# Transposed and permuted inputs in place of on-chip transposes, in a two-layer cross-attention kernel

**Trace summary.** One profiled execution on the slowest core, in us unless ns is written; L12 is line 12 of the kernel. 1 busy time (PEld: TensorE's weight loads), 2 busy tenths in 40 slices (PEclk: granted clock), 3 DMA queues, 4 the chain that ended last, 5 costly groups with the idle time before them and its releaser, 6 DMA issues.

```text
span 511.3 us, 6047 instructions
## 1 busy us (share of the span) xinstructions
PE 389.9 (76%) x2302; PEld 273.1 (53%) x2302; DVE 251.0 (49%) x518; ACT 124.9 (24%) x305; POOL 26.9 (5%) x51
## 2 busy tenths in 40 slices
PE   3669727848579548876889798695878986987897
PEld 2455614535337422654556484583535775745786
DVE  2555637626328713574445456193543533822451
ACT  1120310511322404211435220010445100351120
POOL 5410000000000100000000010000000000000000
PEclk9768969988879959887899999595999998999999
DMA  8950350261101010043000001054000110000000
GB/s 248 371 202 1 75 118 10 58 122 69 51 19 46 20 43 1 0 115 87 3 1 2 39 10 38 25 121 102 1 3 8 42 48 34 2 2 0 22 0 21
DMA packets 22355, 27.84 MB, mean 54 GB/s; under 512 B 1936, under 2 KB 18288, under 8 KB 21744
## 3 DMA queue, kind: packets, MB, share of 16 engines
q1 hardware_dynamic: 21336, 26.42, 17.7%
q10 hardware_dynamic: 992, 1.05, 0.6%
HBM read 21.50 MB, written 5.77 MB: 53 GB/s over the span
## 4 chain that ended last, share of the span: by engine, by line
PE 55%; DVE 13%; DMA 12%; ACT 8%; issue 8%; SPq 3%; POOL 0%; ACTq 0%; DVEq 0%
PE bank L949 51%; DMA Qs<-scratch_cq 7%; ACT probs L659 6%; DVE negmax L854 2%; SPq L456 2%; DMA Qs<-nm_parts 2%; PE bank L997 2%; PE bank L1189 2%; DMA scratch_cq<-parts_cq 2%; DMA const<-in_const 1%; DVE spin L758 1%; DVE H L918 1%; DVE H L922 1%; DVE heads L875 1%; PE bank L1129 1%
## 5 line engine op out<-in xcount | busy, mean ns | idle before, releaser
L854 DVE TENSOR_REDUCE negmax<-bank 128x2 f32<-128x512 f32 (+1 forms) x112 | 74.4, 686 | 64.2 <-PE bank L949 63.0
L949 PE MATMUL bank<-Ks,Qs 72*128 72x256 bf16 (+2 forms) x256 | 44.8, 287 | 50.5 <-issue 24.8
L659 ACT ACTIVATE probs<-bank 128x512 f32<-128x512 f32 x112 | 62.0, 595 | 81.1 <-PE bank L949 80.5
L949 PEld LDWEIGHTS bank<-Ks,Qs 96*128 96x128 bf16 (+1 forms) x256 | 24.4, 108 | 68.2 <-issue 41.2
L949 PE MATMUL bank<-Qs,Ks 74*128 74x256 bf16 (+2 forms) x256 | 43.3, 271 | 16.2 <-ACT probs L659 13.8
L949 PE MATMUL bank<-TV,w_up 128*128 128x256 f32 (+1 forms) x192 | 51.6, 421 | 1.5 <-DVE TL L822 1.5
L949 PE MATMUL bank<-TL,w_up 128*128 128x256 f32 (+1 forms) x192 | 45.2, 382 | 0.0
L949 PEld LDWEIGHTS bank<-TV,w_up 128*128 128x128 f32 (+1 forms) x192 | 38.0, 205 | 10.6 <-issue 3.0
L949 PEld LDWEIGHTS bank<-Qs,Ks 74*128 74x128 bf16 (+1 forms) x256 | 19.0, 101 | 39.1 <-ACT probs L659 29.6
L875 DVE COPY heads<-bank 128x256 f32<-128x256 f32 x32 | 13.4, 423 | 53.8 <-PE bank L949 53.6
L949 PE MATMUL bank<-w_down,H 128*128 128x256 f32 (+1 forms) x176 | 39.2, 380 | 0.0
(11 more groups left out here) (134 smaller groups left out, 467.6 us busy)
## 6 DMA issues: line engine op xcount, KB each, us to landing
Ks<-scratch_ck SPq DMA_DIRECT2D x4, 576.0 KB
Qs<-scratch_cq SPq DMA_DIRECT2D x12, 192.0 KB
scratch_q<-parts_q SPq DMA_DIRECT2D x8, 192.0 KB, 2.2
scratch_k<-parts_k SPq DMA_DIRECT2D x8, 192.0 KB, 2.2
Qs<-scratch_q SPq DMA_DIRECT2D x8, 192.0 KB
Ks<-scratch_k SPq DMA_DIRECT2D x8, 192.0 KB
X<-in_x SPq DMA_DIRECT2D x4, 256.0 KB, 7.0
Qs<-scratch_q SPq DMA_DIRECT2D x8, 128.0 KB
```

The source lines that it names most:

```text
L659: nc.scalar.activation(probs[:, no % RING, :], bank[2 + no % 2][:], ACT.Exp).then_inc(e_ready[layer].sem, 1)
L854: dve.tensor_reduce(negmax[:, b % 2, tile, first:first + n], bank[bank_of[f"scores{layer}", b, u][0]][:].rearrange("p (h k) -> p h k", h=n ...
L949: return nc.tensor.matmul(out, lhsT, rhs, start=start, stop=stop, **kw)
```

**Starting point.**

| | before |
|---|---|
| time, median of 3 runs (lowest to highest) | 509.91 us (509.85 to 512.6) |
| span of the profiled execution | 511.3 us |
| TensorE matmul busy | 389.9 us (76%), 2302 instructions |
| TensorE weight loads busy | 273.1 us |
| VectorE busy | 251.0 us (49%), 518 instructions |
| ScalarE busy | 124.9 us (24%), 305 instructions |
| GpSimd busy | 26.9 us (5%) |
| chain that ended last, by engine | PE 55%, DVE 13%, DMA 12%, ACT 8%, issue 8% |
| read from DRAM, written | 21.50 MB, 5.77 MB |
| DMA, 0 to 15 us | 270 GB/s, share 0.86 |
| DMA, 15 to 30 us | 372 GB/s, share 1.07 |
| DMA, 30 to 60 us | 43 GB/s, share 0.14 |

**Computes.**

```python
# layer 0
memory_proj = einsum('bme,de->bmd', memory, W_mem)
attn = softmax(einsum('bnd,bmd->bnm', x, memory_proj) / sqrt(D))
memory_context = einsum('bnm,bmd->bnd', attn, memory_proj)
gate = sigmoid(einsum('bnf,df->bnd', concat([x, memory_context]), W_gate) + b_gate)
x = rmsnorm(x + gate * memory_context, norm_w)
# layer 1
h = rms_norm(x, ln_in_w)
q, k, v = split(where(vm, h @ v_qkv, h @ l_qkv))        # 16 heads of 16
q, k = apply_rotary(q, k, position_ids, l)
ctx = sdpa(q, k, v, causal=True)
x = x + where(vm, ctx @ v_dense, ctx @ l_dense)
cq = rms_norm(x, ln_post_cross_w) @ cq_w                # 16 heads of 8
ck, cv = split(memory @ ckv_w)
x = x + sdpa(cq, ck, cv, causal=False) @ cdense_w
mi = rms_norm(x, ln_post_attn_w)
v_out = (silu(mi @ v_gate) * (mi @ v_up)) @ v_down      # width 688; l_out alike
x = x + where(vm, v_out, l_out)
```

**Patch.** The host also gives x and the memory transposed (`xT`, `ctxT`), the gate and memory weights transposed, and two weights with their columns permuted. The originals of x and memory are still loaded. The stages `xT`, `memT` and `prep`, their copies, and the two permuting copies on GpSimd go. All batches' transposed inputs have tiles of their own; `UT` goes from three buffers to two. The order of the loads is another. The value tiles are packed (17 or 9 columns per head); a value matmul still takes 32 columns, which now reach into the next heads, and the output rows past the head's own are not used. The list scheduler runs on the tables without these stages, its other numbers being the same.

```diff
-    ("xT", 0.0), ("memT", 0.45), ("xT.out", 0.65), ("memT.out", 0.85), ("y", 1.2), ("y.out", 2.3),
+    ("y", 1.2), ("y.out", 2.3),
...
-PREP = (("prep", 4.0), ("prep.out", 7.3), ("product", 8.4), ("product.out", 9.6), ("masks", 10.3), ("positions", 15.9),
+PREP = (("product", 8.4), ("product.out", 9.6), ("masks", 10.3), ("positions", 15.9),
...
-TAKES = {"ckv": 2, "gate": 2, "unhead0": 2, "unhead1": 2, "prep": 3}
+TAKES = {"ckv": 2, "gate": 2, "unhead0": 2, "unhead1": 2}
...
-          ("xT.out", 3, "cq"), ("y.out", 1, "s0"), ("s0.exp", 3, "miT"), ("memT.out", 2, "ckv"),
-          ("memT.out", 2, "s0"), ("pT.out", 3, "hidden"),
+          ("ciT.out", 2, "cq"), ("y.out", 1, "s0"), ("s0.exp", 3, "miT"), ("pT.out", 3, "hidden"),
...
-        V = two("V", [P, NT, NH, VW])
+        V = two("V", [P, NT, NH * (HD + 1) + VW - HD - 1])
...
-            sp.dma_start(X[:, 0], x_d[0]).then_inc(x_loaded[0].sem, 16)
-            sp.dma_start(ident, t["const"][:, C_ID:C_ID + P]).then_inc(ident_loaded.sem, 16)
-            sp.dma_start(w_mem[:], t["L0_xattn_W_mem"].rearrange("(c p) e -> p c e", p=P)).then_inc(wmem_loaded.sem, 16)
-            sp.dma_start(mem[:, 0], ctx_d[0]).then_inc(mem_loaded[0].sem, 16)
-            sp.dma_start(const[:, C_MQ:], t["const"][:, C_MQ:]).then_inc(c_loaded.sem, 16)
+            load(XT[:, 0], t["xT"][0], xT_loaded[0])
+            load(w_mem[:], t["L0_xattn_W_mem"].rearrange("(c p) e -> p c e", p=P), wmem_loaded)
+            load(memT[:, 0], t["ctxT"][0], memT_loaded[0])
+            load(ident, t["const"][:, C_ID:C_ID + P], ident_loaded)
+            load(mem[:, 0], ctx_d[0], mem_loaded[0])
+            load(const[:, C_MQ:], t["const"][:, C_MQ:], c_loaded)
+            load(X[:, 0], x_d[0], x_loaded[0])
...
-            load(cq_loaded_w, t["L1_xattn_cq_w"].rearrange("(c p) e -> p c e", p=P), cq_loaded)
+            load(XT[:, 1], t["xT"][1], xT_loaded[1])
+            load(memT[:, 1], t["ctxT"][1], memT_loaded[1])
+            load(mem[:, 1], ctx_d[1], mem_loaded[1])
+            load(X[:, 1], x_d[1], x_loaded[1])
+            load(cq_w[:], t["cq_w"], cq_loaded)
...
-            pool.wait_ge(ckv_loaded.sem, 2 * 16)
-            pool.tensor_copy(ck_w[:].rearrange("p (d h) -> p h d", h=NH), ck_loaded_w.rearrange("p (h d) -> p h d", h=NH))\
-                .then_inc(ck_turned.sem, 1)
             for v in (Vc[0], V[0], Vc[1], V[1]):
                 pool.memset(v[:], 0.0).then_inc(pool_consts.sem, 1)
...
-            load(w_gate, t["L0_xattn_W_gate"].rearrange("(c p) f -> p c f", p=P), gate_loaded)
-            load(ck_loaded_w, t["L1_xattn_ckv_w"][:, 0:C], ckv_loaded)
+            load(w_gatemT, t["w_gateT"][:, DC:2 * DC, :], gatem_loaded)
+            load(w_gateT[:], t["w_gateT"][:, 0:DC, :], gate_loaded)
+            load(w_memT[:], t["w_memT"], memT_w_loaded)
+            load(ck_w[:], t["ck_w"], ckv_loaded)
...
-                for h in range(2):
-                    for c in range(DC):
-                        for r in range(DC):
-                            nc.tensor.transpose(bank[banks[h]][:, D * c + P * r:D * c + P * r + P],
-                                                w_gate[:, r, D * h + P * c:D * h + P * c + P], ident)
                 for c in range(DC):
-                    last = nc.tensor.transpose(bank[banks[2]][:, P * c:P * c + P], w_mem[:, c, :], ident)
-                last.then_inc(prep_psum.sem, 1)
...
-            def xT(b, _):
-                wait(x_loaded[b], 0, 16)
-                transposed(claim(bank_of["xT", b, 0][0], xT_ready, b), X[:, b], D, xT_psum)
...
-            def memT_(b, _):
-                wait(mem_loaded[b], 0, 16)
-                transposed(claim(bank_of["memT", b, 0][0], memT_ready, b), mem[:, b], C, memT_psum)
...
-                    last = mm(out[:, 0:S], w_mem[:, c, :], UT[b % 3][:, c, :], c == 0, c == DC - 1)
+                    last = mm(out[:, 0:S], w_mem[:, c, :], XT[:, b, c, :], c == 0, c == DC - 1)
...
-                        last = mm(o, w[:, k, 4 * hg + j, :], rhs, k == 0, k == 1, skip_group_check=True)
+                        at = ((HD, CHD)[layer] + 1) * (4 * hg + j)
+                        last = mm(o, w[:, k, at:at + VW], rhs, k == 0, k == 1, skip_group_check=True)
```

More of the change, by code:

```diff
@@ L117 @@
          "rows0": -1.5, "rows1": -0.1}
-PREP = (("prep", 4.0), ("prep.out", 7.3), ("product", 8.4), ("product.out", 9.6), ("masks", 10.3), ("positions", 15.9),
+PREP = (("product", 8.4), ("product.out", 9.6), ("masks", 10.3), ("positions", 15.9),
         ("trig", 18.8), ("trig.out", 20.9))
-TENSOR = {"xT": 0.43, "memT": 0.21, "y": 0.85, "ckv": 0.85, "s0": 0.85, "pT": 0.43, "am": 0.85, "gate": 3.4, "nT": 0.43,
+TENSOR = {"y": 0.85, "ckv": 0.85, "s0": 0.85, "pT": 0.43, "am": 0.85, "gate": 3.4, "nT": 0.43,
           "qk0": 3.4, "qk1": 3.4, "v": 3.4, "split.q": 0.43, "split.k": 0.43, "scores0": 0.36, "rows0": 0.2, "attend0": 2.0,
@@ L124 @@
           "attend1": 2.7, "unhead1": 0.86, "cctxT": 0.21, "cdense": 0.85, "miT": 0.43, "hidden": 1.7, "down0": 4.7,
-          "down1": 4.7, "prep": 1.7, "product": 0.8, "trig": 0.3}
-VECTOR = {"memT.out": 0.4, "ck.rest": 1.0, "s0.max": 0.8, "s0.norm": 0.8, "am.out": 0.4, "gate.bias": 0.8, "gate.add": 2.2,
+          "down1": 4.7, "product": 0.8, "trig": 0.3}
+VECTOR = {"ck.rest": 1.0, "s0.max": 0.8, "s0.norm": 0.8, "am.out": 0.4, "gate.bias": 0.8, "gate.add": 2.2,
           "scale0": 0.8, "scale1": 0.8, "nT.out": 1.3, "rotate0": 2.0, "rotate1": 2.0, "split.q.rest": 1.8,
@@ L130 @@
           "attend1.out": 0.4, "unhead1.out": 1.4, "cdense.out": 0.6, "scale3": 0.8, "miT.out": 1.3, "hidden.out": 0.9,
-          "down0.out": 0.4, "down1.out": 0.4, "prep.out": 1.2, "product.out": 0.4, "masks": 2.5, "positions": 1.8}
+          "down0.out": 0.4, "down1.out": 0.4, "product.out": 0.4, "masks": 2.5, "positions": 1.8}
 LAST_READ = {"ckv": "ck.rest", "s0": "s0.exp", "gate": "gate.add", "qk0": "rotate0", "qk1": "rotate1",
              "split.q": "split.q.rest", "split.k": "split.k.rest", "cq": "cq.rest",
-             **{k: k + ".out" for k in ("xT", "memT", "y", "pT", "am", "nT", "v", "scores0", "scores1", "rows0", "rows1",
+             **{k: k + ".out" for k in ("y", "pT", "am", "nT", "v", "scores0", "scores1", "rows0", "rows1",
                                         "attend0", "attend1", "unhead0", "unhead1", "ctxT", "dense", "ciT", "cctxT",
-                                        "cdense", "miT", "hidden", "down0", "down1", "trig")},
-             "prep": "product.out"}
-TAKES = {"ckv": 2, "gate": 2, "unhead0": 2, "unhead1": 2, "prep": 3}
+                                        "cdense", "miT", "hidden", "down0", "down1", "trig", "product")}}
+TAKES = {"ckv": 2, "gate": 2, "unhead0": 2, "unhead1": 2}
 SHARED = (("hidden", 1, "down1"), ("rotate0", 1, "split.k"), ("split.q.first", 1, "write.q"), ("split.k.first", 1, "stack0"),
@@ L261, in build @@
         mem = sb("mem", [P, BATCH, NT, C])
+        XT = sb("XT", [P, BATCH, DC, S])
+        memT = sb("memT", [P, BATCH, S])
         vm = sb("vm", [P, BATCH, S], BF16)
@@ L267, in two, with heads_of @@
             return [sb(f"{name}{g}", shape, dt) for g in range(2)]
-        memT = two("memT", [P, S])
         Qs = two("Qs", [P, NH, S], BF16)
         Ks = two("Ks", [P, NH, S], BF16)
-        V = two("V", [P, NT, NH, VW])
-        Vc = two("Vc", [P, NT, NH, VW])
-        UT = [sb(f"UT{g}", [P, DC, S]) for g in range(3)]
+        V = two("V", [P, NT, NH * (HD + 1) + VW - HD - 1])
+        Vc = two("Vc", [P, NT, NH * (CHD + 1) + VW - CHD - 1])
+        def heads_of(v, w):
+            return v[:, :, 0:NH * (w + 1)].rearrange("p n (h w) -> p n h w", h=NH)
+        UT = two("UT", [P, DC, S])
         normed = [sb(f"normed{g}", [P, NT, D]) for g in range(3)]
@@ L301, in build @@
         posi = tanh[:, 0, :].bitcast(I32)
-        w_gate = H[:, 0:2 * DC, :].rearrange("p (c h) d -> p c (h d)", c=DC)
-        cq_loaded_w = H[:, 2 * DC, :].rearrange("p (c e) -> p c e", c=DC)
-        ck_loaded_w = H[:, 2 * DC + 1, 0:C]
+        w_gatemT = H[:, 0:DC, :]
         bank = [stack.enter_context(nc.psum_tensor(f"bank{j}", [P, 512], F32)) for j in range(8)]
@@ L322, in build @@
         c_loaded, pos_loaded, mask_loaded = Signal("c_loaded"), Signal("pos_loaded"), Signal("mask_loaded")
-        gate_loaded, vec_loaded = Signal("gate_loaded"), Signal("vec_loaded")
+        gate_loaded, gatem_loaded, memT_w_loaded, vec_loaded = (
+            Signal(n) for n in ("gate_loaded", "gatem_loaded", "memT_w_loaded", "vec_loaded"))
         late_vec_loaded = Signal("late_vec_loaded")
@@ L327, in build @@
         bconst_ready, pool_consts, eps_ready = Signal("bconst_ready"), Signal("pool_consts"), Signal("eps_ready")
-        cq_loaded, ckv_loaded, ck_turned, cq_turned = (Signal(n) for n in ("cq_loaded", "ckv_loaded", "ck_turned", "cq_turned"))
+        cq_loaded, ckv_loaded = (Signal(n) for n in ("cq_loaded", "ckv_loaded"))
         masks_ready, onehot_ready = Signal("masks_ready"), Signal("onehot_ready")
```

(106 more changed lines are left out.)

8 lines of the change are left out of this document (removed).

**Predicted.** The prediction took batch 0's chain of waits to bound the first 40 us and mostly TensorE work, only 76% busy, to bound the rest. Sum: 510 - 6 (head) - 3.5 (later transposes) = 500.5 us, range 492 to 509.

**After the run.** New time over old: 1.015, so slower.

| | before | after |
|---|---|---|
| time, median of 4 runs (lowest to highest) | 510.84 us (509.85 to 512.6) | 520.01 us (515.47 to 523.82) |
| ratio | | 1.015, 95% interval 1.0087 to 1.0212 |
| span of the profiled execution | 511.3 us | 519.1 us |
| TensorE matmul busy | 389.9 us, 2302 instructions | 384.1 us, 2268 instructions |
| granted TensorE clock, mean | 0.896 | 0.885 |

The account below looks back on a forecast made before the run.

Parts of the forecast that it names:

- the head: Batch 0's first 40 us, running almost alone: removed transposes, an earlier memset and no weight copies save 6 us.
- strongest way to the other side: Whole kernel: the recomputed static order interleaves worse, leaves a stack transfer of the 8.69 us kind uncovered, giving 516 us.
- slower: Whole kernel: the outcome that the change makes it slower, chance 0.07.
- the later transposes: Later batches lose 12 x and 6 memory transposes, 6.2 us of TensorE, a quarter idle: 3.5 us counted.
- the first projection: Batch 0's start: it begins at 5.5 instead of 8.74 us, 3.2 off, of which perhaps 2.5 survives.
- the normalization: Batch 0's two normalizations, spread over 3.07 us behind GpSimd's memset, should take under 1: 2.5 us off.
- VectorE's last copy of transposed weights: Batch 0's start: VectorE's weight-transpose copies, 19.19 to 20.8 us, delayed the product and memory context: about 1 us off.
- Value tiles: Value matmuls: they keep 32 columns per matmul, so packing the tiles changes nothing.
- Loads: Start of the kernel: some 1.7 MB more loads take 5 to 6 us, before the stack transfers need the queues.

**Why the prediction was wrong.**

The prediction was 500.5 us: 6 us less in the head (batch 0's first stages, which run almost alone) and 3.5 us less later. The kernel took 520.01 us against 510.84.

**Main cause.** The change altered the input of the list scheduler, and the new static order costs more than the removed work gives. With everything of the change kept and only the old order of the stages put back, and with it that order's PSUM banks, the kernel took 503.97 us, 0.9877 of the time before (0.9782 to 0.9973). With the new order in the kernel before, it took 534.36 us, part of which is due to where the transposes were put back. So the order costs about 2.8% in the changed kernel (1.015 / 0.9877), 14 to 16 us, and the rest of the change gives 1.2%. What the banks alone do was not tried. The extra loads, the packed value tiles and the two-buffer `UT` are inside the faster kernel. Besides the stages one more number of the scheduler's tables changed, the rule for `UT`'s buffers, three to two; run again with three, the scheduler puts out the same list, so it is the removed stages that reorder it.

**The step that failed.** The sum priced each stage removed as if all others kept their places: it put the new order at nothing, and the runs put it at 14 to 16 us. That the order would be worse stood in the prediction only as the strongest way to the other side, with 516 us; the chance of "slower" was set at 0.07. It took one uncovered stack transfer of 8.69 us for the cost; what lay uncovered was batch 1's self-attention keys (8.35 us) and copies of row maxima (6.43 and 5.04 us). With the old order the sum nearly comes out, 9.5 us forecast and 7 us measured by the medians (510.92 to 503.97), but by two errors that cancel: the head gave more than 6 us and the later transposes nothing, as told below. The diff said outright that the scheduler runs again on shortened tables, and the trace before showed TensorE waiting 4 to 10 us at each stack transfer: a kernel in which the place of a few stages is worth as much as all the transposes.

**How the order loses.** In the new list batch 1's head stands earlier (its gate ran 13.6 us earlier than before), and its first score tiles stand between batch 0's attention units. From SyncE's issue of batch 1's key write to the score matmul's start it took 14.5 us (89.25 to 103.75), and 15.2 us (90.61 to 105.80) with the old order: the transfer is no slower. But in the old order TensorE worked through batch 0's attention in the meantime, and its heads were transposed at 98.78 us, in the new order at 117.78. The scheduler's table lets 7.0 us pass from `stack0` (37.0) to `scores0` (44.0), half of what the traces show. The old list was made with the same 7.0 us, so the number alone does not make a bad list. It matters for the new one: run on the changed kernel's tables with all offsets from `scores0` on 7.0 us later, the scheduler puts one of batch 1's score tiles between batch 0's attention units instead of four. No run shows what that list would take. Between the two traces with equal work the span differs by 17.5 us (519.1 and 501.6): 10.5 us more TensorE idle time (135.0 and 124.5, span less busy) and 7.0 us more busy time (384.1 and 377.1) for the same 2268 matmuls. Of the waits over 2 us there are 92.5 and 76.4 us.

The second part, 7.0 us, goes with the clock (0.885 and 0.908 over the whole span). The windows of both traces, first the changed kernel, then the same kernel in the old order (window, us, busy and count of PE, PEld, DVE, ACT, POOL, granted clock, DMA share, GB/s):

```profile
90.00:98.00 8.00, 2.90 (x13) 1.43 (x13) 2.70 (x6) 2.15 (x4) 0.00 (x0) 0.50 0.74 156
98.00:111.00 13.00, 6.17 (x41) 3.21 (x42) 1.81 (x3) 1.79 (x3) 0.00 (x0) 0.56 0.25 72
111.00:118.00 7.00, 5.74 (x76) 3.14 (x74) 2.62 (x5) 3.37 (x6) 0.00 (x0) 1.00 0.05 9
```

```profile
90.00:98.00 8.00, 6.66 (x92) 4.00 (x84) 2.61 (x7) 4.30 (x9) 0.00 (x0) 1.00 0.61 142
98.00:111.00 13.00, 5.75 (x33) 4.43 (x34) 5.91 (x12) 0.00 (x0) 0.00 (x0) 0.74 0.43 97
```

In the waits the granted clock fell to 0.50, which is the lower level of 1.2 GHz, and the first matmuls behind them ran at it: in the new order in all of 90 to 98 us and most of 98 to 111, behind waits of 4.45 and 8.35 us, in the old one in part of 98 to 111, behind one of 5.93 us. The Trainium skill, "TensorE: Matmul & The Clock Gate", section "What's actually happening", says that there are two levels, the lower one after idling; the trace agrees (0.50 and 1.00). But the 7.0 us are not the order's alone. The kernel with the old order up to batch 2's gate had as little idle time as the one with all of it (123.4 and 124.5 us), and yet its clock was 0.889 and TensorE was busy for 385.2 us, more than in the new order. Up to batch 0's heads, where these two kernels have the same stages in the same order, TensorE was busy for 66.8 and 64.0 us. So some microseconds of clock come and go between traces, and the two traces do not say how the 14 to 16 us divide between waiting and clock.

**No single stretch.** I had thought at first that the four misplaced tiles around 92 to 111 us were the loss. Moving them behind batch 0's attention, and batch 1's stack transfers with them, gave 518.71 us, nothing that can be told from 520.01. Keeping the old order up to batch 0's self-attention gave 514.04 us, up to batch 2's gate 509.7 us, throughout 503.97 us; the loss before and the loss behind batch 0's self-attention are each just clear of the intervals. Nor does it help to reorder the queue: two pairs of small copies of row maxima issued ahead of the large transfers made the kernel slower, 529.11 us, as they held back the transfer that TensorE was waiting for (8.35 us became 14.05).

**The head: right in kind, too small.** Forecast 6 us, measured 9.05 us at the end of the first gate (31.11 to 22.06 us). Its parts: the first projection 3.0 us earlier (8.74 to 5.73); the normalization 2.5 us shorter (3.07 to 0.62), no longer held by GpSimd's memset; 1.3 us up to the gate's start (25.16 to 18.34, 6.8 in all), of which 0.74 us had been TensorE's wait for VectorE's last copy of transposed weights, forecast at 1; and 2.2 us that I had not counted, the gate itself, 5.95 against 3.72 us for the same 16 matmuls, as the windows over exactly that gate show, first before, then after:

```profile
25.16:31.11 5.95, 5.95 (x16) 4.55 (x16) 2.62 (x4) 0.42 (x1) 0.00 (x0) 0.62 1.06 383
```

```profile
18.34:22.06 3.72, 3.72 (x16) 2.96 (x16) 2.62 (x4) 0.42 (x1) 0.00 (x0) 1.00 1.05 345
```

The granted clock over the gate was 0.62 and 1.00. These 2.2 us are no sure saving of the change, as they come and go with the clock: in the trace of the changed kernel with the old order up to batch 2's gate, which keeps the change's gain in the head, the same gate took 5.76 us at a clock of 0.64. Without them the head gave 6.8 us for the 6 forecast.

On the memset: of the two normalizations of before the first started at 16.08 us and took 2.40 us, the second followed at 18.40 us, just after the memset had ended (11.16 + 7.17 = 18.33); after, the memset ended at 10.40 us, before the 0.62 us pair. The kernel before with the new order has the converse: it kept the late memset (until 18.19 us), but the pair came only at 19.51 us, and took 0.62 us. The Trainium skill, "SBUF — State Buffer", section "SBUF: two separate sides", says that VectorE and GpSimd share a port pair as an exclusive lock, which VectorE needs only for some kinds of operation (among them those in a two-port mode), and that the loser fully blocks; the trace agrees.

**The later transposes: 3.5 us forecast, about nothing measured.** With the old order the trace is 9.6 us ahead of before at batch 0's heads (108.37 and 98.78) and 9.6 us ahead at the last down stage (498.91 and 489.27). These are two single traces. By them the 6.2 us of TensorE work removed later gave nothing, and most of it turned into waiting: TensorE's eight long waits for stack transfers sum to 49.0 us before and to 52.9 us in the old order without the transposes, 3.9 us more. That the transposes lay ahead of waits that a transfer ends is the reading of it; it was not tried apart.

**What held.** Value tiles: matmuls on them take 379 ns in the median before and after. Loads: the added 1.7 MB did not hold up the first stack transfer (TensorE waited 9.76 us for batch 0's keys before, 9.48 us with the loads and the old order), and the kernel that has them and the old order is the fastest here.

**What to carry to other kernels.**

Where a build-time scheduler fixes the order, removing stages is two changes: the work, and a new order. Measure them apart by striking the stages from the old list first; here that is 504 against 520 us. Compare the new list's costs for long transfers with the trace before trusting it (here 7.0 against 14.5 us); that a corrected cost gives a faster list was not tried. Do not count work that stands in front of a wait for a transfer.

**What the runs showed that was not expected.**

- A mended queue can hurt: two pairs of small copies ahead of a large transfer cost 9 us (529.11 against 520.01): the issuing engine, which waits in order, wrote batch 1's keys at 93.44 instead of 89.25 us.
- Idle time can be paid twice, but not in proportion: for the same 2268 matmuls TensorE was busy 377.1 us in the old order, 384.1 in the new and 389.3 us with the small copies first, at mean granted clocks of 0.908, 0.885 and 0.870 and with 124.5, 135.0 and 137.6 us idle. With the old order up to batch 2's gate it was idle for 123.4 us only, and busy for 385.2 us at 0.889.
- The kernel before ranged from 507.12 to 516.77 us in 19 runs, so the smaller differences here rest on the intervals and not on single traces.
